# A two-layer graph attention network on eight cores: the order of the steps, and who makes the low parts of the weights

## The edit

The steps of all five lists are put in another order. The set of steps of a list stays the same, and so does the computation. The wait of the first W_lin product of a layer stays with whichever HP step comes first in its list. `LOW_ON_VECTOR` names, for each of the four groups of sides, those whose low part VectorE makes; GpSimd makes the others. VectorE's number goes from 4 to 9 in the first group, from 7 to 6, from 4 to 5, and from 3 to 7 in the last. Of the diff, the lists PLAIN and LAST and the first half of CHANGE are left out.

```diff
-LOW_ON_VECTOR = ((3, 5, 7, 11,), (0, 2, 3, 4, 5, 9, 10,), (2, 3, 4, 5,), (3, 5, 7,))
+LOW_ON_VECTOR = ((3, 4, 5, 6, 7, 8, 9, 10, 11,), (0, 2, 4, 5, 9, 10,), (2, 3, 6, 7, 8,), (0, 1, 4, 7, 8, 10, 11,))
...
 FIRST_STEPS = """
-    X.0.1 N.0.1 V.0 X.1.1 P.0 VD.2 VS.0 N.1.1 X.2.1 X.3.1 N.2.1 N.3.1 VS.1 VS.2 P.1 WL.0 V.1 V.2 P.2 P.3 VD.3 X.0.2
-    M.0.0.2 N.0.2 VD.4 M.0.2.4 V.3 M.1.0.2 X.1.2 M.1.2.4 WL.1 A VS.3 VD.5 WT.0 VS.4 V.4 M.2.0.4 WBL.0 WA.0 WB.0 S.0
-    VD.6 VS.6 M.3.0.4 VS.5 V.5 WCL.0 R.1 WC.0 VD.7 R.0 M.4.0.4 V.6 VD.8 M.5.0.4 V.7 SY.0 VD.9 N.1.2 WB.1 VS.7 WT.1 SA.0
-    WBL.1 S.1 WA.1 V.8 VD.10 M.6.0.4 VS.8 VS.9 WCL.1 XL.2.2 R.3 V.9 SA.1 WC.1 VS.10 XL.3.2 S.2 R.2 M.7.0.4 VD.11 SX.0
-    X.2.2 X.3.2 WL.2 V.10 V.11 M.8.0.4 M.9.0.4 VD.12 N.2.2 N.3.2 SL.0 RL.1 WT.2 WB.2 VS.11 VL SY.1 VD.13 V.12 WC.2
-    WBL.2 WA.2 RL.0 VS.13 RL.2 VS.12 SL.1 S.3 RL.3 VD.14 WCL.2 V.13 M.10.0.4 M.11.0.4 S.4 V.14 VD.15 SX.1 VD.16 VS.14
+    V.0 X.0.1 X.1.1 VD.2 N.0.1 N.1.1 VS.0 X.2.1 N.2.1 V.1 X.3.1 N.3.1 P.0 P.1 P.2 VD.3 V.2 VD.4 M.0.0.2 VS.1 VS.2 X.0.2
+    P.3 M.1.0.2 V.3 X.1.2 VS.3 M.0.2.4 M.1.2.4 VD.5 V.4 VD.6 WL.0 WB.0 V.5 A VS.4 WT.0 WBL.0 VS.5 WA.0 SA.0 SA.1
+    M.2.0.4 M.3.0.4 S.0 WL.1 V.6 VS.6 WC.0 VD.7 WL.2 N.0.2 XL.2.2 SL.0 WCL.0 VD.8 R.1 R.0 WB.1 WT.1 SY.0 WBL.1 M.4.0.4
+    M.5.0.4 V.7 N.1.2 XL.3.2 VS.7 WA.1 VS.8 WCL.1 R.2 SX.0 VD.9 V.8 R.3 S.1 WC.1 M.6.0.4 WT.2 VD.10 V.9 M.7.0.4 VS.9
+    VS.10 V.10 WB.2 X.2.2 S.2 M.8.0.4 SY.1 VD.11 S.3 X.3.2 VD.12 N.2.2 V.11 WBL.2 RL.1 VS.13 VS.11 M.9.0.4 V.12 VD.13
+    VS.12 VD.14 SL.1 N.3.2 WA.2 WCL.2 WC.2 M.10.0.4 V.13 M.11.0.4 RL.0 RL.3 S.4 V.14 SX.1 VS.14 VL VD.16 RL.2 VD.15
...
 CHANGE_STEPS = """
...
-    HH.1.21 VS.6 HL.1.12 HL.1.21 HP.1.6 CE.0 C.0 HP.1.7 CE.1 HP.1.3 VS.7 SY.1 M.0.0.4 VS.3 VS.4 V.3 V.4 C.1 WA.1 CP.2
-    M.1.0.4 SX.1 WT.0 WBL.0 C.2 VD.6 F.0 VD.5 WB.0 M.2.0.4 V.5 VS.5 M.3.0.4 VD.7 adj WC.0 FA.0 FA.1 F.1 WCL.0 WT.1
-    WBL.1 S.0 V.6 M.4.0.4 WB.1 V.7 M.5.0.4 VD.8 CE.2 RL.1 VD.9 CE.3 WL.2 V.8 WCL.1 VS.8 VS.9 WC.1 S.1 M.6.0.4 CP.3 F.2
-    VS.10 VD.10 C.3 M.7.0.4 A RL.0 S.2 V.9 VX.3 VD.11 VS.11 M.8.0.4 V.10 V.11 F.3 VD.12 M.9.0.4 VS.12 FA.2 FA.3 S.3
-    RL.2 WA.2 VD.13 WB.2 WT.2 WBL.2 V.12 VD.14 M.10.0.4 S.4 M.11.0.4 VS.13 VS.14 RL.3 V.13 WC.2 VD.15 WCL.2 V.14
...
+    CE.1 HH.1.22 HH.1.12 HH.1.21 C.0 SL.1 SY.1 CP.0 HP.1.7 SX.1 HP.1.3 M.0.0.4 V.3 VS.3 VS.4 V.4 WT.0 C.1 M.1.0.4 VD.6
+    F.0 WBL.0 CP.1 M.2.0.4 WB.0 FA.0 RL.0 F.1 C.2 VD.5 M.3.0.4 V.5 WC.0 WA.0 WT.1 WCL.0 VD.7 WB.1 V.6 WBL.1 WL.2 VS.6
+    S.0 M.4.0.4 VD.8 FA.1 CE.2 VS.5 S.1 M.5.0.4 VS.7 WCL.1 VS.8 V.7 WC.1 WA.1 RL.1 VD.9 F.2 CP.2 V.8 VD.10 M.6.0.4 CE.3
+    VS.9 CP.3 V.9 VD.11 S.2 C.3 V.10 M.7.0.4 M.8.0.4 V.11 F.3 VS.10 S.3 WB.2 RL.2 WT.2 VD.12 WBL.2 FA.2 VD.13 RL.3
+    M.9.0.4 M.10.0.4 VS.11 VS.12 V.12 WCL.2 WC.2 VD.14 FA.3 M.11.0.4 V.13 A V.14 VS.13 VD.15 WA.2 S.4 VX.3 VS.14
...
 NEXT_STEPS = """
-    UC.0 HP.1.2 TX.0.1 U.0 HK.0.5 SA.0 SL.0 U.1 UC.1 HA.0.d+b EM HK.0.1 HK.0.6 HA.0.c+b S.5 HP.0.1 HH.0.11 adj HP.0.5
-    VD.15 VX.1 TX.2.1 FA.0 VS.4 HA.0.t+b EX VS.14 HP.0.2 VD.16 HL.0.11 HP.0.3 FA.1 EP HP.1.1 HL.0.22 TX.1.1 HA.1.d+b
-    HP.0.6 HH.0.12 HK.1.1 HP.1.4 HL.0.12 TX.3.1 HH.0.22 HK.1.5 T.2 CP.0 VS.12 RES.0 ET HK.1.4 TL.2 FA.2 TL.1 HK.1.6
-    VX.2 TL.0 TL.3 HP.0.7 HL.0.21 HA.1.e+b T.1 HP.1.5 HA.1.c+b HP.1.6 HP.0.4 T.0 CP.1 HP.1.3 SA.1 VS.6 T.3 C.0 HP.1.7
-    HA.1.t+b HH.1.11 VS.13 VX.3 HH.0.21 HH.1.22 SY.0 HL.1.11 SX.0 HH.1.12 HL.1.22 M.0.0.4 HH.1.21 HL.1.12 M.1.0.4 A V.3
-    VS.3 VD.5 HL.1.21 V.4 CE.0 VD.4 CE.1 M.2.0.4 C.1 V.5 VS.8 VD.6 M.3.0.4 VS.5 VS.9 F.0 VD.7 S.0 V.6 V.7 VD.8 CP.2
-    VD.12 RES.1 V.13 M.4.0.4 M.5.0.4 C.2 VS.7 V.8 VS.10 VD.9 FA.3 S.1 M.6.0.4 SY.1 VS.11 SX.1 V.9 CE.2 M.7.0.4 C.3
-    VD.11 VD.10 V.10 VD.13 VD.14 CP.3 F.1 F.2 V.11 V.12 S.2 S.3 M.8.0.4 CE.3 M.9.0.4 V.14 F.3 M.10.0.4 M.11.0.4 S.4
-    SL.1
+    V.12 FA.3 HP.0.5 SA.0 UC.0 UC.1 S.5 U.0 U.1 VD.14 EM VD.15 HK.0.1 TX.0.1 HP.0.2 HP.1.2 HA.0.d+b HK.0.5 EX HK.0.6
+    TX.3.1 SL.0 FA.0 adj HK.1.1 HP.0.1 VX.1 VX.2 EP HH.0.11 HP.1.1 HA.0.c+b HA.1.d+b VX.3 V.14 TX.2.1 HL.0.11 HH.0.12
+    VD.4 VD.13 HL.0.12 VS.3 HA.0.t+b T.0 T.3 HL.0.22 HP.0.6 HP.1.4 HH.0.22 ET TX.1.1 VS.13 HK.1.6 T.2 TL.3 HP.0.3
+    HP.0.7 HK.1.5 FA.2 VS.12 TL.0 CP.0 HK.1.4 VD.16 TL.2 TL.1 T.1 HP.1.5 HH.0.21 RES.0 HL.1.11 HH.1.11 HH.1.12 HA.1.c+b
+    CP.1 VD.12 HH.1.22 HP.1.6 HA.1.t+b HP.0.4 HL.1.12 HA.1.e+b VS.5 C.0 HH.1.21 HL.0.21 HL.1.22 HP.1.7 SY.0 SX.0 HP.1.3
+    FA.1 M.0.0.4 M.1.0.4 V.3 HL.1.21 V.4 CE.0 CE.1 VS.4 VD.5 M.2.0.4 V.5 VD.6 RES.1 VS.6 C.1 F.0 M.3.0.4 VD.7 V.6 VD.8
+    S.0 VS.14 A M.4.0.4 CE.2 VS.7 SA.1 C.2 V.7 V.8 VD.9 VS.8 M.5.0.4 F.1 V.9 S.1 M.6.0.4 M.7.0.4 VS.9 CP.2 C.3 VD.11
+    VD.10 V.13 V.10 V.11 S.2 CE.3 M.8.0.4 VS.10 M.9.0.4 CP.3 SL.1 VS.11 F.2 S.3 F.3 M.10.0.4 M.11.0.4 SY.1 SX.1 S.4
...
```

More of the change, by code:

```diff
@@ L99 @@
+    VS.10 V.10 WB.2 X.2.2 S.2 M.8.0.4 SY.1 VD.11 S.3 X.3.2 VD.12 N.2.2 V.11 WBL.2 RL.1 VS.13 VS.11 M.9.0.4 V.12 VD.13
+    VS.12 VD.14 SL.1 N.3.2 WA.2 WCL.2 WC.2 M.10.0.4 V.13 M.11.0.4 RL.0 RL.3 S.4 V.14 SX.1 VS.14 VL VD.16 RL.2 VD.15
 """
 PLAIN_STEPS = """
-    UC.0 SA.0 U.0 U.1 HP.1.2 HP.0.2 HA.0.d+b EM HK.0.5 UC.1 SA.1 HK.0.1 CP.0 EX TX.0.1 HA.0.c+b SL.0 HK.0.6 VX.1 HP.0.5
-    TX.1.1 HA.0.t+b TX.2.1 S.5 HP.0.1 CP.1 HP.0.3 HP.1.1 VS.6 HL.0.22 HK.1.1 VX.2 HP.0.6 TL.0 VS.7 VS.8 VX.3 adj HP.1.4
@@ L105 @@
[L105 to L109, removed]
@@ L110 @@
-    VD.12 F.2 M.9.0.4 VD.13 F.3 RL.3 V.12 VD.14 V.13 FA.2 FA.3 VD.15 S.3 M.10.0.4 M.11.0.4 S.4 V.14 VD.16 RL.2 VS.14
+    TX.1.1 SA.0 HK.0.5 UC.0 UC.1 U.0 U.1 HP.0.2 HA.0.d+b HP.0.5 VX.1 HK.0.1 TX.0.1 EX HA.0.c+b S.5 HP.0.1 EM HP.1.2
+    HK.1.1 HA.1.d+b HP.0.3 HK.0.6 HA.0.t+b HP.1.1 T.0 HP.0.6 SA.1 VX.2 HL.0.22 HH.0.12 TX.3.1 HP.1.4 TL.0 HL.0.11
+    HL.0.12 HK.1.4 TX.2.1 HP.0.7 EP HP.1.5 HH.0.22 HK.1.5 HP.1.6 HH.0.11 T.3 ET HK.1.6 TL.3 TL.1 TL.2 T.1 HH.1.11 adj
+    HA.1.c+b VS.3 T.2 HH.1.22 HP.0.4 HH.0.21 HA.1.t+b HL.1.11 HL.1.12 HL.0.21 HL.1.22 HP.1.3 HH.1.12 HA.1.e+b HH.1.21
@@ L111 @@
+    HL.1.21 C.0 HP.1.7 VX.3 CP.0 CP.1 SL.0 V.3 M.0.0.4 M.1.0.4 CE.0 CE.1 VS.6 C.1 VD.5 VS.7 V.4 M.2.0.4 V.5 SY.0 VS.4
+    VS.8 SX.0 CP.2 CP.3 M.3.0.4 VS.5 C.2 F.0 F.1 VD.6 RL.1 V.6 VD.7 VS.11 VS.12 FA.0 VD.8 S.0 M.4.0.4 RL.0 CE.2 M.5.0.4
+    S.1 F.2 V.7 VD.9 V.8 VS.9 M.6.0.4 FA.1 VD.10 A CE.3 V.9 FA.2 M.7.0.4 VD.11 VS.10 F.3 RL.3 C.3 SY.1 V.10 SX.1 RL.2
+    SL.1 VD.12 V.11 VS.13 S.2 M.8.0.4 VD.13 M.9.0.4 FA.3 V.12 VD.14 S.3 V.13 M.10.0.4 M.11.0.4 S.4 VD.15 VS.14 V.14
+    VD.16
 """
 CHANGE_STEPS = """
-    TX.0.1 HP.0.2 TX.1.1 UC.0 UC.1 S.5 SA.0 SL.0 U.0 HP.0.5 HP.0.1 HK.0.5 SA.1 U.1 T.0 CP.0 HK.0.1 WL.0 HK.0.6 HA.0.d+b
@@ L116 @@
-    EX TX.3.1 HP.1.4 T.3 EM HH.0.12 HP.0.6 TL.0 EP HP.0.3 HH.0.11 HA.0.c+b HH.0.22 HP.0.7 HA.0.t+b HL.0.11 TL.3 SL.1
-    HK.1.1 HK.1.4 T.1 HP.1.1 HL.0.22 HP.0.4 CP.1 TL.1 ET HA.1.d+b TX.2.1 HH.1.11 T.2 HL.0.12 HL.1.11 TL.2 HK.1.6 VX.2
-    SY.0 HP.1.2 VX.1 HA.1.t+b HP.1.5 HH.0.21 HK.1.5 HL.0.21 WA.0 HL.1.22 HH.1.22 HA.1.c+b HA.1.e+b WL.1 SX.0 HH.1.12
-    HH.1.21 VS.6 HL.1.12 HL.1.21 HP.1.6 CE.0 C.0 HP.1.7 CE.1 HP.1.3 VS.7 SY.1 M.0.0.4 VS.3 VS.4 V.3 V.4 C.1 WA.1 CP.2
-    M.1.0.4 SX.1 WT.0 WBL.0 C.2 VD.6 F.0 VD.5 WB.0 M.2.0.4 V.5 VS.5 M.3.0.4 VD.7 adj WC.0 FA.0 FA.1 F.1 WCL.0 WT.1
@@ L121 @@
-    WBL.1 S.0 V.6 M.4.0.4 WB.1 V.7 M.5.0.4 VD.8 CE.2 RL.1 VD.9 CE.3 WL.2 V.8 WCL.1 VS.8 VS.9 WC.1 S.1 M.6.0.4 CP.3 F.2
-    VS.10 VD.10 C.3 M.7.0.4 A RL.0 S.2 V.9 VX.3 VD.11 VS.11 M.8.0.4 V.10 V.11 F.3 VD.12 M.9.0.4 VS.12 FA.2 FA.3 S.3
-    RL.2 WA.2 VD.13 WB.2 WT.2 WBL.2 V.12 VD.14 M.10.0.4 S.4 M.11.0.4 VS.13 VS.14 RL.3 V.13 WC.2 VD.15 WCL.2 V.14
+    TX.1.1 TX.0.1 UC.0 UC.1 HP.0.5 HK.0.5 HK.0.1 T.0 S.5 HK.0.6 HP.0.1 U.0 U.1 HA.0.d+b HA.0.c+b WL.0 EX EP EM TX.3.1
+    HA.0.t+b HH.0.12 HL.0.22 VX.2 HH.0.22 HH.0.11 HP.0.2 HP.0.3 HP.0.6 TL.0 TL.3 T.3 ET TL.1 HK.1.1 HA.1.d+b WL.1
@@ new lines @@
+    HP.1.4 T.1 HH.1.11 HP.0.7 TX.2.1 HP.1.1 T.2 SA.0 SL.0 HL.0.11 HL.0.12 TL.2 adj HA.1.t+b HL.1.11 HL.0.21 HA.1.c+b
+    HK.1.5 HP.0.4 HK.1.6 SY.0 HA.1.e+b HL.1.22 HH.0.21 HP.1.2 SX.0 HL.1.12 SA.1 HK.1.4 HP.1.6 HP.1.5 HL.1.21 CE.0 VX.1
+    CE.1 HH.1.22 HH.1.12 HH.1.21 C.0 SL.1 SY.1 CP.0 HP.1.7 SX.1 HP.1.3 M.0.0.4 V.3 VS.3 VS.4 V.4 WT.0 C.1 M.1.0.4 VD.6
+    F.0 WBL.0 CP.1 M.2.0.4 WB.0 FA.0 RL.0 F.1 C.2 VD.5 M.3.0.4 V.5 WC.0 WA.0 WT.1 WCL.0 VD.7 WB.1 V.6 WBL.1 WL.2 VS.6
+    S.0 M.4.0.4 VD.8 FA.1 CE.2 VS.5 S.1 M.5.0.4 VS.7 WCL.1 VS.8 V.7 WC.1 WA.1 RL.1 VD.9 F.2 CP.2 V.8 VD.10 M.6.0.4 CE.3
@@ L137 @@
+    FA.1 M.0.0.4 M.1.0.4 V.3 HL.1.21 V.4 CE.0 CE.1 VS.4 VD.5 M.2.0.4 V.5 VD.6 RES.1 VS.6 C.1 F.0 M.3.0.4 VD.7 V.6 VD.8
+    S.0 VS.14 A M.4.0.4 CE.2 VS.7 SA.1 C.2 V.7 V.8 VD.9 VS.8 M.5.0.4 F.1 V.9 S.1 M.6.0.4 M.7.0.4 VS.9 CP.2 C.3 VD.11
+    VD.10 V.13 V.10 V.11 S.2 CE.3 M.8.0.4 VS.10 M.9.0.4 CP.3 SL.1 VS.11 F.2 S.3 F.3 M.10.0.4 M.11.0.4 SY.1 SX.1 S.4
 """
 LAST_STEPS = """
-    HP.0.5 UC.0 UC.1 U.0 S.5 HP.0.1 HK.0.5 HA.0.d+b HL.0.11 HP.0.2 HK.0.1 U.1 HH.0.11 HP.1.2 EM HP.0.6 CP.0 HK.0.6 EX
```

(9 more changed lines are left out.)

## What the kernel has to compute

```python
# x: (128, 64, 768), adj: (128, 64, 64) of 0 and 1, all float32; weights: (2, 768, 768)
h = maximum(layernorm(x), 0)
for l in range(2):
    m_left  = einsum('bsh,oh->bso', h, W_left[l])
    m_right = einsum('bsh,oh->bso', h, W_right[l])
    u_left  = einsum('bih,bjh->bij', h, m_left) / sqrt(768)
    u_right = einsum('bih,bjh->bij', h, m_right) / sqrt(768)
    u = u_left * triu(adj, 0) + u_right * swapaxes(triu(adj, 1), 1, 2)
    e = exp(u) * adj
    attention = e / (sum(e, axis=2, keepdims=True) + 1e-10)
    h_lin = einsum('bsh,oh->bso', h, W_lin[l]) + b_lin[l]
    ctx = attention @ h_lin
    h = relu((ctx - mean) / (std(ddof=1) + 1e-3) * ln_a[l] + ln_b[l])
return x + h
```

## Where the time went without the edit

| | |
|---|---|
| time, median of 3 runs | 383.06 us (382.19 to 383.07) |
| the profiled execution's own time | 385.96 us |
| its span on the slowest core (all cores 377.0 to 384.2) | 384.2 us |
| PE (TensorE, matmuls) busy | 342.5 us, 89% |
| DVE (VectorE) busy | 286.1 us, 74% |
| ACT (ScalarE) busy | 168.3 us, 44% |
| POOL (GpSimd) busy | 163.3 us, 43% |

### Its profile

One profiled execution on the slowest core, in us unless ns is written; L12 is line 12 of the kernel. 1 busy time (PEld: TensorE's weight loads), 2 busy tenths in 40 slices (PEclk: granted clock), 3 DMA queues, 4 the chain that ended last, 5 costly groups with the idle time before them and its releaser, 6 DMA issues.

```text
span 384.2 us, 5012 instructions; the slowest of 8 cores (377.0 to 384.2 us)
## 1 busy us (share of the span) xinstructions
PE 342.5 (89%) x1727; PEld 299.0 (78%) x1727; DVE 286.1 (74%) x512; ACT 168.3 (44%) x276; POOL 163.3 (43%) x135
## 2 busy tenths in 40 slices
PE   5699998889999999999998899769999999999850
PEld 2498877689888888898986688569978888789740
DVE  3569798949967786697879878445958947765887
ACT  3644573664553423465544543433643331333540
POOL 3431657350454443404756566630083613800261
PEclk9699999999999999999999999969999999999996
DMA  7999477888503296581067767862533375330024
GB/s 194 212 179 171 109 215 117 198 153 143 105 18 98 82 214 135 175 132 15 14 121 121 191 127 126 197 138 39 129 63 101 82 187 143 103 84 15 2 82 164
DMA packets 127608, 46.99 MB, mean 122 GB/s; under 512 B 85536, under 2 KB 122912, under 8 KB 127360
## 3 DMA queue, kind: packets, MB, share of 16 engines
q1 hardware_dynamic: 90128, 28.45, 35.1%
q10 hardware_dynamic: 37456, 18.22, 19.5%
HBM read 35.95 MB, written 8.13 MB: 115 GB/s over the span
## 4 chain that ended last, share of the span: by engine, by line
PE 46%; DVE 16%; DMA 15%; ACT 7%; POOL 7%; issue 5%; SPq 2%; ACTq 1%; DVEq 0%; POOLq 0%
PE pm L804 25%; PE pm L935 6%; PE pu L935 4%; DMA rows<-in_L_gnn_W_right_dram 3%; POOL wr L746 3%; DMA side<-in_L_gnn_W_left_dram 3%; DMA rows<-in_L_gnn_W_left_dram 3%; POOL rows L715 3%; DVE wl L1146 2%; PE pm L823 2%; PE pu L897 2%; SPq L524 2%; PE pc L935 2%; DMA side<-in_L_gnn_W_right_dram 2%; DMA rows<-in_L_gnn_W_lin_dram 2%
## 5 line engine op out<-in xcount | busy, mean ns | idle before, releaser
L804 PE MATMUL pm<-ht,wr 128*128 128x512 f32 x828 | 194.3, 391 | 7.9 <-DVE gt L1146 5.5
L804 PEld LDWEIGHTS pm<-ht,wr 128*128 128x128 f32 x828 | 153.6, 188 | 41.7 <-DVE gt L1146 7.1
L715 POOL TENSOR_TENSOR rows<-rows 128x384 f32<-128x384 f32 x44 | 50.7, 1171 | 66.6 <-DVE ht L1146 58.8
L746 POOL TENSOR_TENSOR wr<-side,wr 128x768 fp32r<-128x768 f32 x24 | 46.7, 1948 | 59.7 <-ACT wr L1038 56.3
L1146 DVE TENSOR_TENSOR gt<-pm,gt 128x512 fp32r<-128x512 f32 x48 | 32.6, 686 | 33.6 <-ACT gt L1047 33.4
L1047 ACT CAST gt<-pm 128x512 fp32r<-128x512 f32 x48 | 27.7, 584 | 53.9 <-PE pm L804 46.3
L1038 ACT CAST wr<-side 128x768 fp32r<-128x768 f32 x40 | 33.3, 836 | 40.4 <-DMA side<-in_L_gnn_W_right_dram 16.5
L765 POOL TENSOR_TENSOR hs<-rows,hs 128x768 fp32r<-128x768 f32 x16 | 30.6, 1927 | 6.1 <-ACT hs L1006 6.1
L735 POOL TENSOR_TENSOR col<-col,powers 128x1 f32<-128x1 f32 x16 | 11.0, 685 | 42.8 <-ACT col L1121 28.0
L935 PE MATMUL pm<-wl,hs 128*128 128x384 f32 x144 | 27.5, 337 | 1.4 <-DVE gt L1146 0.8
L897 PEld LDWEIGHTS pu<-gt,ht 128*128 128x128 f32 x192 | 26.9, 200 | 1.6 <-DVE gt L1146 0.4
(11 more groups left out here) (134 smaller groups left out, 465.6 us busy)
## 6 DMA issues: line engine op xcount, KB each, us to landing
side<-in_L_gnn_W_left_dram ACTq DMA_DIRECT2D x19, 384.0 KB, 5.1
side<-in_L_gnn_W_right_dram ACTq DMA_DIRECT2D x19, 384.0 KB, 5.0
side<-in_x_dram SPq DMA_DIRECT2D x13, 384.0 KB, 5.5
h_dram<-side SPq DMA_DIRECT2D x12, 384.0 KB, 3.6
rows<-h_dram SPq DMA_DIRECT2D x48, 96.0 KB, 4.4
rows<-in_L_gnn_W_lin_dram SPq DMA_DIRECT2D x40, 96.0 KB, 5.2
rows<-in_L_gnn_W_right_dram ACTq DMA_DIRECT2D x4, 384.0 KB, 4.5
out_dram<-side SPq DMA_DIRECT2D x4, 384.0 KB, 4.1
```

Of the source, the lines that this page charges most:

```text
L715: return nc.gpsimd.tensor_tensor(dst, a, b, op).then_inc(made, 1)
L746: nc.gpsimd.tensor_tensor(slot[:, LO], raw_side(n), slot[:, HI].bitcast(F32), ALU.subtract).then_inc(v_split, 1)
L804: last = nc.tensor.matmul(pm[:, k % M_BANKS, t0 * P:t1 * P], wr[:, k % RING, a, kc, :], ht[:, kc, t0:t1, b, :], start=(kc == 0 and n == 0) ...
```

## Forecast, written ahead of the run

It took TensorE to bound the kernel, with only its idle time and clock able to move. The terms were 383.1 - 6 - 1 + 2 + 0.5 = 378.6 us, with a range of 372.5 to 385.5.

## Timing with the edit

The kernel now needs 2.4% less time.

The new kernel takes 373.52 us (372.70 to 375.27, 4 runs) against 383.06 (382.19 to 383.11, 4 runs): a ratio of 0.9762, with a 95% interval of 0.9725 to 0.98. In some executions of any of these kernels a part of the cores runs at a lower granted clock and takes some per cent longer; such runs are left out of every ratio. The eight cores' spans go from a median of 379.2 to one of 369.3 us.

The account below looks back on a forecast made before the run.

Parts of the forecast that it names:

- The stop ahead of NEXT's first W_lin product: Mid-kernel TensorE wait for W_lin's low parts: from 6.05 to 1 or 2 us, clock staying up, 6 us less.
- The clock's share: Nine matmuls after the mid-kernel wait: low clock costs about 1.7 us, plus some 0.5 us in the product behind.
- VS.12 leaving GpSimd: Mid-kernel: this low part held WA.2 on GpSimd until 245.60; it moves to VectorE, within the 6 us gain.
- WCL.1 standing behind CE.3, and so the last load of W_lin going late: VectorE, mid-kernel: WCL.1 moves ahead of CE.3 and M.6's eviction; with other moves, WCL.2 ends about 4 to 5 us earlier.
- The transposes of the last load (WT.2) standing behind F.3: Mid-kernel, new list: WT.2 now stands behind F.3, counted against the gain, without a size of its own.
- The first list: Start of the kernel: M.0's earlier first half gains perhaps 1 us; VectorE's five more subtractions add 2 us of eviction waits.
- The next-to-last list: VS.3 moves to GpSimd behind SL.0, delaying the load of side 5: 0.5 us more.
- The way to the other side: First list: W_lin's steps queue between VectorE's evictions, TensorE loses 8 us or more, kernel takes 386 us; slower given 0.26.

## Looking back

### Why the prediction was wrong

It gave 378.6 us, with a range from 372.5 to 385.5, which holds the 373.5 us measured, and it called the change faster. It forecast a gain of 4.5 us where 9.5 were measured. The main cause of the outcome is the CHANGE list: put alone into the kernel before, it takes 5.4 of the 6.7 us off CHANGE's jobs and 1.6 of the 2.3 us off NEXT's products, with a ratio of 0.981 where the whole change gives 0.9762. Within it one piece is necessary: the low part of side 12 (VS.12) on VectorE, instead of on GpSimd ahead of WA.2, GpSimd's work on the last third of W_lin. With that piece alone taken out of the new kernel, the two stretches are back at 65.2 and 26.0 us, which is 8.6 us more, and the kernel takes 383.5 us on a chip on which the kernel before takes 385.0, a ratio of 0.9961. It is not sufficient: the same piece in the old list gives 0.9965. There the low parts that WA.2 waits for are ready 54.7 us after M.0 and not 51.9, and a stop of 4.2 us stays.

- **The stop ahead of NEXT's first W_lin product: right place, wrong size. This is the step that failed most.** It was to shrink from 6.05 to 1 or 2 us with the clock staying up, and this was put at 6 us in all; its own parts, 4 to 5 us of stop and 2.2 us of clock, add up to 6.3 to 7.3. The stop shrank to 0.7 us or less on every core (medians of 6.0 and 0.1), CHANGE's jobs fell by 6.7 us to 58.7, and NEXT's products by 2.3. Together 9.0 us: 5.9 of them are the stop, 2.3 are the slow matmuls behind it, and 0.8 is not in either. The clock's share was sized well, though from two different views of the profile: from the first of the nine matmuls to the next group it is 3.05 us before and 1.56 to 1.70 after, 1.4 us and not 1.7, and later products bring the sum to 2.3. What was sized too small is the time by which the last part of W_lin becomes ready earlier: 5.7 us where 4 to 5 were expected. Of it 3.5 us come from W_lin's last low parts (WBL.2) being ready earlier, 1.6 from WA.2 no longer waiting behind VS.12, and 0.7 from the way between WA.2 and the end.
- **LAST's list, the last of the five, was left out of the sum without a reason.** It gives 2.2 us: from 32.1 to 29.9 in the traces, and the kernel before with this list alone has 30.0 and a ratio of 0.988 (0.9807 to 0.9954). The trace of before had shown the gaps: W_lin products that waited 0.27 and 0.58 us for ScalarE's copies, and 1.69 us ahead of the third context product.
- **VS.12 leaving GpSimd: right, and more than was said.** The prediction had it hold WA.2, from 243.80 to 245.60 in the trace before. It also holds ScalarE's queue, through the load VD.14 that waits for it there: with VS.12 put behind WA.2, still on GpSimd, ScalarE stood for 6.73 us and the kernel was slower, a ratio of 1.0117. With VS.12 on VectorE in the old list (and one cast of W_lin put ahead of a weight's) the stretch fell by 2.6 us.
- **WCL.1 standing behind CE.3, and so the last load of W_lin going late: right, but only half of it.** WCL.1, the low part whose end lets this load go, ended 3.2 us earlier after M.0. Its place behind CE.3, the first part of a layer norm, had cost 1.65 us on every core. Another 1.6 us came from a step that the prediction did not name: GpSimd's work on the second third of W_lin (WA.1) stood behind the low part of side 7, which the new kernel gives to VectorE. Taking both waits away in the old list did not help. There WCL.1 still ended at 39.8 us after M.0, since the steps ahead of it came later, and the kernel was 1.0% slower.
- **The transposes of the last load (WT.2) standing behind F.3: charged as a loss, on balance a gain.** In the old list they stood behind the low part of M.9 and began 1.1 us after the load had landed on seven of eight cores; in the new one they begin with the landing on six. F.3 held them on two cores, for 2.6 us on the slowest and 1.1 on another.
- **The first list: the sum about right by luck, the parts not.** One us was to come from M.0's earlier first half and two to be lost to VectorE. But M.2 begins 1.0 us later than before, and from there to PLAIN's first product nothing is lost (50.5 us against 50.7). With PLAIN's products the loss at PLAIN's first job is 1.3 us, against 1 forecast. On the slowest cores the stop moved to between 20 and 40 us; TensorE's idle time between 60 and 78 us fell from 2.65 to 0.25 us.
- **The next-to-last list: nothing.** Half a us was charged for VS.3 on GpSimd; NEXT's jobs take 57.2 us in both.
- **The way to the other side, VectorE's queue in the first list costing 8 us, did not occur:** the stretch from M.2 to PLAIN's first product is 50.5 us against 50.7.

The Trainium skill, "GPSIMD Engine Reference", section "Engine selection", puts GpSimd at about half of VectorE's speed for elementwise work on two inputs. The trace agrees: GpSimd's low part takes 1.84 us and VectorE's 0.96. But this difference of 0.9 us is not what the change earns; it earns what stood behind such an operation: with this one low part back on GpSimd, where it waits for its load, WA.2 began 6.7 us later.

### What to carry to other kernels

An operation that waits for a load is priced by what stands behind it in its engine's queue, not by its length: before moving one, list what follows it there, and follow the loads that wait for it to the queue that issues them. Take each list of a change by itself for the sum, the last one too, since a gain near the end is kept in full. When a long stop of TensorE goes, count the slow matmuls behind it with it, but only if the stop becomes short; here stops of 3.3 us and more still cost half of that loss or all of it.

### What the runs showed that was not expected

The clock loss behind the stop does not grow in proportion to the stop. Taking the stop's length and the time from the first of the nine matmuls to the next group, on each core of all traces: with a stop of at most 1.43 us (16 cores) it is 1.56 to 1.70 us; with one of 4.98 us or more (33 cores) it is 2.97 to 3.05 us. Of the 15 cores with a stop between 3.27 and 4.67 us, eleven have 2.96 to 3.05 and four have 2.28 to 2.59. The granted clock shows it too. Busy time of core 5 of the kernel before; the columns are the stretch and its length, PE, PEld, DVE, ACT and POOL busy, granted clock, DMA share and GB/s:

```profile
244.00:250.00 6.00, 3.19 (x15) 2.30 (x13) 1.38 (x2) 2.24 (x4) 5.84 (x6) 1.00 0.89 193
250.00:256.00 6.00, 2.76 (x9) 2.76 (x10) 3.44 (x3) 2.17 (x3) 3.46 (x2) 0.55 0.62 150
```

and of core 5 of the new kernel:

```profile
250.00:256.00 6.00, 6.00 (x36) 6.00 (x35) 4.28 (x8) 2.14 (x5) 0.00 (x0) 1.00 0.65 95
```

The clock in the stretch with the stop is 0.55, close to the lower of TensorE's two levels, 1.2 of 2.4 GHz; without it it is 1.00. So in the kernel with VS.12 on VectorE in the old list the stop fell from 6.0 to 4.2 us (medians), and on six of its eight cores none of the clock came back.
